# Distances kept in memory by column block and fetched back in sixteen transfers, and all weight splitting placed after the recurrence

**Profile.** One profiled execution on the slowest core, in us unless ns is written; L12 is line 12 of the kernel. 1 busy time (PEld: TensorE's weight loads), 2 busy tenths in 40 slices (PEclk: granted clock), 3 DMA queues, 4 the chain that ended last, 5 costly groups with the idle time before them and its releaser, 6 DMA issues.

```text
span 870.6 us, 16171 instructions
## 1 busy us (share of the span) xinstructions
PE 739.9 (85%) x5740; PEld 583.8 (67%) x5740; DVE 644.0 (74%) x1346; ACT 440.5 (51%) x881; POOL 442.1 (51%) x379
## 2 busy tenths in 40 slices
PE   6860087757768998999999999989889999999998
PEld 4650055524546786678877788778668878878987
DVE  6740278879668889998799989798998797444342
ACT  4850078847435544356454555743446445555533
POOL 6000000000135676679867898677678968443443
PEclk9986599988979999999999999999999999999999
DMA  7777604456601411111111111111022121000000
GB/s 253 176 177 227 145 15 139 137 178 198 218 12 38 134 38 36 51 37 39 36 38 37 38 50 38 28 35 38 25 85 87 37 86 49 1 25 2 25 26 25
DMA packets 67082, 66.53 MB, mean 76 GB/s; under 512 B 13158, under 2 KB 56235, under 8 KB 66748
## 3 DMA queue, kind: packets, MB, share of 16 engines
q1 hardware_dynamic: 66396, 61.09, 24.6%
q10 hardware_dynamic: 608, 4.42, 1.5%
HBM read 51.15 MB, written 12.85 MB: 74 GB/s over the span
## 4 chain that ended last, share of the span: by engine, by line
PE 46%; DVE 18%; issue 6%; POOL 2%; ACT 2%; POOLq 0%; DVEq 0%; ACTq 0%
PE bank L1344 9%; PE bank L1133 7%; PE bank L1134 6%; PE bank L1135 6%; DVE d_acc L1937 4%; PE bank L1332 3%; PE bank L1276 3%; PE bank L1288 2%; DVE d_xc L1954 2%; DVE d_y L1974 2%; PE bank L1405 1%; PE bank L1406 1%; PE bank L1407 1%; DVE d_zs L1947 1%; PE bank L1154 1%
## 5 line engine op out<-in xcount | busy, mean ns | idle before, releaser
L1937 DVE SCALAR_TENSOR_TENSOR d_acc<-bank,cw,d_acc 128x504 f32<-128x504 f32 (+2 forms) x192 | 140.7, 733 | 40.7 <-ACT d_acc L1549 35.6
L1709 POOL TENSOR_TENSOR d_steps<-d_da_s,tri 128x1024 fp32r<-128x1024 f32 x64 | 125.0, 1954 | 24.3 <-DVE d_da_s L1899 24.3
L1344 PE MATMUL bank<-w_out,d_yg 128*128 128x256 f32 x512 | 128.2, 393 | 0.0
L1730 POOL TENSOR_TENSOR d_yg<-d_y,d_zs 128x512 f32<-128x512 f32 x64 | 84.1, 1314 | 85.1 <-DVE d_y L1974 85.0
L1696 POOL MEMSET d_gate<- 128x4 f32 x1 | 0.1, 109 | 205.2 <-POOLq L337 205.2
L1721 POOL TENSOR_TENSOR d_M<-d_decay,d_G 128x512 f32<-128x512 f32 x64 | 87.3, 1364 | 33.2 <-PE bank L1332 19.0
L1344 PEld LDWEIGHTS bank<-w_out,d_yg 128*128 128x128 f32 x512 | 92.5, 190 | 14.4
L1549 ACT ACTIVATE d_acc<-bank,cb,cw 128x512 f32<-128x512 f32 x64 | 49.7, 777 | 82.5 <-PE bank L1135 82.4
L1750 POOL TENSOR_TENSOR d_steps<-d_th,d_steps 128x256 fp32r<-128x256 f32 x72 | 53.0, 757 | 72.2 <-ACT d_steps L1645 70.2
L1740 POOL TENSOR_TENSOR d_accq<-d_accq,d_ysq 128x512 f32<-128x512 f32 x60 | 79.2, 1321 | 0.1
L1133 PE MATMUL bank<-XA,w_in 128*128 128x512 f32 x164 | 70.0, 427 | 10.9 <-DVE d_acc L1937 10.0
(11 more groups left out here) (315 smaller groups left out, 1852.9 us busy)
## 6 DMA issues: line engine op xcount, KB each, us to landing
cr<-in_ctx_dram SPq DMA_DIRECT2D x32, 512.0 KB, 5.3
d_w_tile<-w_low SPq DMA_DIRECT2D x64, 256.0 KB, 2.6
w_raw<-in_L_attn_W_in_dram ACTq DMA_DIRECT2D x2, 2128.0 KB, 13.3
w_low<-a_ct SPq DMA_DIRECT2D x16, 256.0 KB, 2.4
w_in<-e_pair SPq DMA_DIRECT2D x16, 256.0 KB, 3.7
e_pair<-a_ct SPq DMA_DIRECT2D x9, 256.0 KB, 2.5
X<-in_x_dram SPq DMA_DIRECT2D x4, 512.0 KB, 7.8
cr<-in_L_ffn_W_dram SPq DMA_DIRECT2D x16, 128.0 KB, 2.5
```

Of the source, the lines that this page charges most:

```text
L1344: mm = pe.matmul((p_o0, p_o1)[t // 2][:, half(t)], lhsT=yg[:, i % 2, P * t:P * t + P], rhs=w_out[:, c, :], start=(c == 0 and t % 2 == 0), ...
L1709: pool.tensor_tensor(steps[:, i % 2], da_s[:, g % 2, :, 2 * c:2 * c + 2].rearrange("p q (h o) -> p q h o", o=1).broadcast_to([P, 2 * GT, 2 ...
L1730: pool.tensor_tensor(yg[:, i % 2], y1[:, i % 2], zs[:, i % RING], ALU.mult).then_inc(sm["yg_done"], 1)
L1937: ins = v.scalar_tensor_tensor(a, p_x[:, :].rearrange(AL, t=T)[:, :, 0:T - back], cw[:, i % CT, k:k + 1], a, ALU.mult, ALU.add)
```

**Timings so far.**

| what | value |
|---|---|
| time, median of 3 | 874.19 us (873.47 to 875.95) |
| the profiled execution: its time, its span | 872.41 us, 870.6 us |
| busy PE, DVE, ACT, POOL | 739.9, 644.0, 440.5, 442.1 us |
| mean granted TensorE clock | 0.943 of full speed |
| DMA moved | 66.53 MB, mean 76 GB/s |

**Task.**

```python
D = sqrt(maximum(aa + bb - 2.0 * small @ large.T, 0.0))     # small: context (256 x 256), large: LN(x) (64 x 256)
r = d_ij + jnp.minimum(jnp.minimum(up, left), diag)          # recurrence over all (i, j)
choice = jnp.argmin(jnp.stack([cd, cu, cl]))                 # path back from (T1-1, T2-1)
expanded = zeros((T_large, d)).at[j_idx].add(small[i_idx])   # rows of the context gathered along the path
...
x = x + align(ctx, LN(x))
x = x + mamba2(LN(x), W_in, conv_w, ..., norm_w, W_out)
x = x + moe(LN(x), gate_W, W1, W2, Ws1, Ws2, ...)            # 8 experts and a shared one
```

**Change tried.** Distances lie in memory as (block, item, row, 64 columns), so that a store writes pieces of 64 numbers and a transfer back reads 16 rows of 64 numbers in one stretch. All 16 tiles go through memory; after the last store, 16 transfers (4 quarters of the rows x 4 blocks, half on the queue of SP, half on that of ACT) bring them back, and the recurrence waits quarter by quarter. No weight piece is split within the recurrence (AHEAD = 0): all 26 are split after it. The first context tiles for the second block are loaded between the stores of pieces, and the scaling of `w_out` by `nw` moves to the start of the second block.

```diff
@@ -76,12 +76,12 @@
     x_rows = x.rearrange("b t d -> (b t) d").rearrange("(n p) d -> p n d", p=P)
     out_rows = out.rearrange("b t d -> (b t) d").rearrange("(n p) d -> p n d", p=P)
     ctx_tiles = ctx_rows.rearrange("b (h p) d -> p b h d", p=P)
-    dist = nc.dram_tensor("distances", (NB, T, S), F32, kind="Internal").ap()
+    dist = nc.dram_tensor("distances", (BLOCKS, NB, T, BI), F32, kind="Internal").ap()
 
     w_low = nc.dram_tensor("w_low", (CT, P, 2, KC, P), F32, kind="Internal").ap()
 
     e_pair = nc.dram_tensor("e_pair", (E + 1, 2, P, 2, D), F32, kind="Internal").ap()
-    dist_rows = dist.rearrange("b j i -> (b j) i")
+    dist_rows = dist.rearrange("g b j i -> (b j) g i")
 
     with ExitStack() as ctx:
         def sb(name, shape, dt=F32):
@@ -289,6 +289,8 @@
                 c, o = piece_columns(i)
                 return w_raw[:, c, o:o + PIECE], w_in[:, c, o:o + PIECE], lower
 
+            AHEAD = 0
+
             def piece_columns(i):
 
                 k = i - E - 1
@@ -319,20 +321,18 @@
                     tiles(it)
                 tiles(a_it - 1, last=True)
 
-            def copy_rows(engine, n, blocks):
+            quarter = T // 4
+
+            def reload(engine, q, blocks):
 
                 for g in blocks:
-                    for b in range(PAIR):
-                        row = 32 * QUAD[g] + n * PAIR + b
-                        engine.dma_start(Dk[row:row + 1, CHUNK * g:CHUNK * g + T, :],
-                                         ds[T * b:T * b + T, n % 2, BI * g:BI * g + BI]).then_inc(dist_in[g], 16)
+                    first = CHUNK * g + quarter * q
+                    engine.dma_start(Dk[32 * QUAD[g]:32 * QUAD[g] + 32, first:first + quarter, :],
+                                     dist[g, :, quarter * q:quarter * q + quarter, :]).then_inc(dist_in[q], 16)
 
             def stores_before(n, par):
 
                 return (n - par) * 8
-
-            groups = ((0, 5), (5, 10), (10, NT - 2))
-            straight = NT - groups[-1][1]
 
             with nc.Block() as block:
                 @block.gpsimd
@@ -443,15 +443,8 @@
                     def store(n):
 
                         sp.wait_ge(a_root, n + 1)
-                        sp.dma_start(dist_rows[n * P:n * P + P, :], ds[:, n % 2, :]).then_inc(dist_out[n % 2], 16)
-
-                    def reload(first, end):
-
-                        for par in range(2):
-                            sp.wait_ge(dist_out[par], 16 * len(range(par, end, 2)))
-                        for g in range(BLOCKS):
-                            sp.dma_start(Dk[32 * QUAD[g] + PAIR * first:32 * QUAD[g] + PAIR * end, CHUNK * g:CHUNK * g + T, :],
-                                         dist[PAIR * first:PAIR * end, :, BI * g:BI * g + BI]).then_inc(dist_in[g], 16)
+                        sp.dma_start(dist_rows[n * P:n * P + P], ds[:, n % 2, :].rearrange("p (g i) -> p g i", g=BLOCKS)
+                                     ).then_inc(dist_out[n % 2], 16)
 
 
                     tokens(0)
@@ -465,14 +458,11 @@
                     for n in range(NT):
                         if n + CR < NT:
                             load(n + CR)
-                        if n < NT - straight:
-                            store(n)
-                        else:
-                            sp.wait_ge(a_root, n + 1)
-                            copy_rows(sp, n, range(BLOCKS) if n < NT - 1 else range(2))
-                        for first, end in groups:
-                            if n == end + (0 if end == NT - straight else 1):
-                                reload(first, end)
+                        store(n)
+                    for par in range(2):
+                        sp.wait_ge(dist_out[par], 16 * NT // 2)
+                    for q in range(4):
+                        reload(sp, q, range(2))
 
                     def look_ups(c, n):
                         sp.wait_ge(b_step, c + n)
@@ -504,7 +494,6 @@
                             sp.dma_start(w_low[first:first + PIECE // P, :, which, c, :].rearrange("u p n -> p u n"),
                                          lower.rearrange("p (u n) -> p u n", n=P)).then_inc(low_out[i % 4], 16)
 
-                    sp.wait_ge(a_root, NT)
                     for e in range(E + 1):
                         load_expert(e)
                     sp.wait_ge(s_const, 1)
@@ -512,15 +501,14 @@
                     for c in range(0, CHUNKS - 1, 2):
                         next(small, None)
                         look_ups(c, 2)
-                        if c // 2 >= 1:
-                            store_piece(c // 2 - 1)
                     look_ups(CHUNKS - 1, 1)
-                    store_piece(E)
-                    sp.wait_ge(up_out[0], 16 * (E + 1))
-                    for k in range(CR):
-                        sp.dma_start(cr[:, k], ctx_tiles[:, PAIR * k:PAIR * k + PAIR]).then_inc(ctx_in[k], 16)
-                    for i in range(E + 1, PIECES):
+                    for i in range(AHEAD, PIECES):
                         store_piece(i)
+                        if i == E + 2:
+                            sp.wait_ge(up_out[0], 16 * (E + 1))
+                        if i >= E + 2 and (i - E) % 3 == 2 and i < E + 2 + 3 * CR:
+                            k = (i - E - 2) // 3
+                            sp.dma_start(cr[:, k], ctx_tiles[:, PAIR * k:PAIR * k + PAIR]).then_inc(ctx_in[k], 16)
                     for k in range(4):
                         sp.wait_ge(low_out[k], 16 * sum(low_stores(i) for i in range(k, PIECES, 4)))
                     sp.wait_ge(s_w, 16 * N_W)
@@ -637,8 +625,8 @@
 
                     for s in range(SLOTS):
                         k, r = divmod(s, CHUNK)
-                        if r == 0 and k < BLOCKS:
-                            v.wait_ge(dist_in[k], 16 * (len(groups) + straight * PAIR))
+                        if s % quarter == 0 and s < T:
+                            v.wait_ge(dist_in[s // quarter], 16 * BLOCKS)
                         if s:
                             v.wait_ge(b_scan, s)
                         if s >= CHUNK and s % HALF == 0:
@@ -734,8 +722,10 @@
                         act.activation(ds[:, par, :], dd[:, par, :], ACT.Sqrt).then_inc(a_root, 1)
 
                     ahead(act, fetch, root)
-                    act.wait_ge(a_root, NT)
-                    copy_rows(act, NT - 1, range(2, BLOCKS))
+                    for par in range(2):
+                        act.wait_ge(dist_out[par], 16 * NT // 2)
+                    for q in range(4):
+                        reload(act, q, range(2, BLOCKS))
 
 
                     def upper_half(i):
@@ -802,11 +792,9 @@
                             code(k - 1)
                         if 2 * k + 1 < SLOTS // HALF - HALF:
                             edges(2 * k + 1)
-                        if k // 2 <= E:
-                            (upper_half, lower_half)[k % 2](k // 2)
                     carry(CHUNKS - 2)
-                    upper_half(E + 1)
-                    for i in range(E + 1, PIECES):
+                    upper_half(AHEAD)
+                    for i in range(AHEAD, PIECES):
                         if i + 1 < PIECES:
                             upper_half(i + 1)
                         lower_half(i)
@@ -815,16 +803,13 @@
                     act.wait_ge(s_w, 16 * N_W)
                     act.wait_ge(w_turned, 1)
                     turned = bank[3][:, :].rearrange("p (r c) -> p r c", c=32)
-                    act.activation(nw[:, :], turned[:, TAPS + 1, 0:CT], ACT.Copy).then_inc(w_turned, 1)
+                    act.activation(nw[:, :], turned[:, TAPS + 1, 0:CT], ACT.Copy)
                     act.activation(cw[:, :, :], turned[:, 0:TAPS, 0:CT].rearrange("p k c -> p c k"), ACT.Copy, scale=0.5)
                     act.activation(cw_bc[:, :].rearrange("p (k o) -> p k o", o=1), turned[:, 0:TAPS, CT:CT + 1], ACT.Copy, scale=0.5)
                     act.activation(cb[:, :], turned[:, TAPS, 0:CT], ACT.Copy, scale=0.5)
                     act.activation(cb_bc[:, :], turned[:, TAPS, CT:CT + 1], ACT.Copy, scale=0.5)
                     act.activation(b_1[:, :], turned[:, TAPS + 2, 0:E + 1], ACT.Copy)
                     act.activation(d_ch[:, :], turned[:, TAPS + 3, 0:CT], ACT.Copy)
-                    act.wait_ge(w_turned, 2)
-                    for c in range(CT):
-                        act.activation(w_out[:, c, :], w_out[:, c, :], ACT.Copy, scale=nw[:, c:c + 1])
                     act.activation(a_exp[:, :], a_exp[:, :], ACT.Exp)
 
                 @block.tensor
@@ -929,10 +914,8 @@
                         if k >= 1:
                             differences(k - 1)
                             combine(k - 1)
-                        if k // 2 <= E:
-                            (raw_part, upper_part)[k % 2](k // 2)
-                    raw_part(E + 1)
-                    for i in range(E + 1, PIECES):
+                    raw_part(AHEAD)
```

(3 more changed lines are left out.)

**Forecast.** The prediction took VectorE's serial distances, recurrence and look-ups to set the first block's end. Gains of 25.5 us (18 us earlier start plus 7.5 us stop) + 2 - 5, about 23 us, gave 851 us, range 841 to 861.

**After the run.** The edit saved 5.0% of the run time.

The changed kernel takes 830.19 us (827.40 to 831.53, 4 runs) beside 873.83 us for the kernel before (871.66 to 875.95): ratio 0.9497, 95% interval 0.9462 to 0.9531. It is 43.6 us faster, about twice the forecast gain; 851 us, with a range of 841 to 861 us, was too slow.

The account below looks back on a forecast made before the run.

Parts of the forecast that it names:

- the sign: Whole kernel: the change makes it faster, chance 0.95; within 0.3% 0.02, slower 0.03.
- the two causes: First block, VectorE: idle 30.90 us awaiting transfers into Dk, and a 7.51 us stop from ScalarE behind the first weight piece.
- the main term: Between distances and recurrence: the recurrence starts at 80 us instead of 98.3, gaining 18 us.
- Small stores: While distances are computed: stores in pieces of 64 numbers load the queues; allowed for in the recurrence start at 80 us.
- The stop of 7.5 us: Inside the recurrence: the stop from ScalarE goes entirely, as no weight piece stands in its way; 7.5 us gained.
- The zero counted for the rest of the recurrence: Recurrence: taking out pieces gives at most some 5 us over 70, a falling clock could take it back; counted 0.
- The wait for the path's last table: End of the path: its last table comes some 2 us earlier, with no piece's store ahead in the queue.
- The 5 us lost at the end: End of first block: nine more pieces' transfers, some 18 us, mostly covered by slack; w_out scaling leaves; 5 us lost.
- The strongest way to the other side: Recurrence: TensorE at half clock, about 1 us more in 18 chunks; small stores and late pieces 10 us dearer: about 879 us.

**Why the prediction was wrong: the sign and the two causes were right, the main term was half its size.**

**The main cause.** The recurrence starts 34.25 us earlier (64.04 instead of 98.29 us), and its stop of 7.51 us at the first weight piece is gone; the stretch from its start to the first look-up is 13.5 us shorter in all. The earlier start comes from fetching the distances only after the last store, in sixteen transfers of which four must have landed; the shorter stretch from having no weight piece in the recurrence. Each part alone is worth much less: with the new way of the distances and the old place of the pieces the kernel took 855.5 us, with the pieces moved and the distances as before 862.52 us (the kernel before, measured beside them, 871.71 us), savings of 16.2 and 9.2 us, beside 43.6 us for both. With the distances alone changed, the recurrence stopped for 22.45 us at its first weight piece, waiting for expert weights; with neither part that stop was 7.51 us. So taking the pieces out saves 14.9 us more once the recurrence starts early, most of the 18 us by which the whole exceeds its parts.

**The step that failed: "I let the recurrence start at 80 us, not 98.3: 18 us gained."** The term measured 34.25 us. It took the last distances at about 71.1 us as fixed and sized only the wait behind them. But the distances were themselves held up by the fetches among them: the roots, which end the distances, waited 13.5 us for their stores. With no fetch there the last root ended at 57.21 us, 13.9 us earlier; the other 2 us of the shortfall are the wait behind it, 6.83 us where the prediction allowed 8.9. With two groups of fetches put back in, in long stretches, the last root ended at 64.4 us: about half of the delay comes with these fetches in that form too, the other half with the short pieces. The row with 5.24 us of idle time ahead of the last roots showed this delay, and the prediction used only its end.

**The wait behind the last root** fell from 27.19 to 6.83 us. Both kernels want a quarter of the distances before the first step: before, one block of 64 columns, whose last copies stood in SP's queue behind the last group of fetches (15.33 us to issue); after, the first 16 rows, which are fetched first. `W_in`, issued ahead of that last group, made 6.7 us of the gap: in the kernel before with `W_in` issued later it was 20.5 us, and SP issued the group in 5.95 us. The rest lies in the order of the transfers, in the issue of the group and in the copies of single rows. How it splits between these was not tried.

**Small stores were feared for nothing.** The prediction let stores in pieces of 64 numbers load the queues. They landed in a median of 3.1 us, and in 3.2 us where the changed kernel stored whole rows; the recurrence started at 64.04 and 64.7 us with the two layouts. The layout by block gave the start 0.7 us (and the span 3.8 us in all); the order of the transfers did the work.

**The stop of 7.5 us went entirely, as predicted.** The zero counted for the rest of the recurrence was low: 4.9 us came, most of it from the wait for codes, which fell from 4.4 to 0.7 us. (The prediction said at most some 5; its own row, 3.4 of 32 us idle, makes 7.4 over 70.) TensorE's granted clock did not fall without the pieces (0.95 over the recurrence, 0.92 before). The wait for the path's last table shrank by 1.1 us, where 2 were counted.

**The 5 us lost at the end were right in size (5.4 us), and in cause at most in part.** The prediction blamed the transfers of nine more weight pieces beside the look-ups (some 18 us, by its figures 18.8, most of it covered by slack). The last thing that the block waited for was 24 matmuls that hold TensorE's clock and start behind the last piece: they ran from 173.00 to 180.38 us, where before they ran from 213.58 to 219.45 us, within the look-ups. Without them the gap between path and second block fell from 7.95 to 3.04 us. The transfers can have put off the start of these matmuls: they were busy (0.87 of the time at 268 GB/s from the first look-up to the second block), and ScalarE waited 5.0 us in all, in four stops, for stores of pieces to land (waits of the changed kernel between 134 and 173.1 us: in total, times, longest):

```profile
ACT a_ct L745 <- DMA w_low<-a_ct: 5.0, 4, 1.6
```

How much of the 5.4 us goes back to that was not tried.

**The strongest way to the other side**, TensorE at half clock in the recurrence and dear stores, did not come about: the granted clock there was 0.95, and the small stores landed in 3.1 us.

**What to carry to other kernels.**

A time at which a stage ends is no constant when the change takes transfers out of that stage: look first at what held the stage itself up, here the 13.5 us of roots waiting for their stores behind fetches. And before a later start of a chain is credited as gained, ask which other input it then outruns: starting the recurrence 34 us earlier alone lengthened its next stop from 7.5 to 22.45 us. Work that only fills time (matmuls that hold a clock) has to be placed again when the work in front of it moves.

**What the runs showed of the hardware that had not been expected.**

Stores of 128 KB in pieces of 256 bytes landed as soon as those in pieces of 1024 bytes: a median of 3.1 and 3.2 us. Fetches of 128 KB in pieces of 256 bytes were a little slower than those in stretches of 4 KB: a median of 6.9 instead of 5.9 us to landing, 6.17 instead of 3.59 us for SP to issue its eight, and a start of the recurrence 0.7 us later. The Trainium skill, page "DMA: Bandwidth & Descriptors", section "Specifications", gives 512 bytes as the least size for full rate; the stores of these runs show no such loss, the fetches a small one.

Transfers issued by one engine slowed those of the other: in the kernel before, with `W_in` (issued by ScalarE) moved behind SP's last fetch, the gap from last root to recurrence fell from 27.2 to 20.5 us, and SP issued its last four fetches in 5.95 us instead of 15.33. The Trainium skill, page "DMA: Bandwidth & Descriptors", section "Issuing engines are not separate DMA queues", says that transfers run on the same DMA engines whichever engine issued them; this run agrees.

The 24 matmuls took 7.38 us, not the 5.87 us of before. In the windows of the changed kernel the granted clock (the last but two of the columns) is 0.64 of full speed in their first half and 0.91 in their second, after a short pause (0.97 us) of TensorE. Narrower windows show its two levels: it stays at full speed (2.4 GHz) at first, falls to half (1.2 GHz) while the matmuls run, and comes back before they end:

```profile
173.00:176.80 3.80, 3.80 (x11) 3.04 (x12) 0.00 (x0) 2.83 (x10) 0.00 (x0) 0.64 0.26 74
176.80:180.60 3.80, 3.58 (x14) 2.49 (x13) 0.00 (x0) 0.00 (x0) 0.00 (x0) 0.91 0.00 0
...
173.00:173.75 0.75, 0.75 (x3) 0.64 (x4) 0.00 (x0) 0.75 (x2) 0.00 (x0) 1.00 1.03 296
...
174.50:175.25 0.75, 0.75 (x4) 0.56 (x3) 0.00 (x0) 0.75 (x1) 0.00 (x0) 0.50 0.00 0
...
177.50:178.25 0.75, 0.75 (x5) 0.61 (x4) 0.00 (x0) 0.00 (x0) 0.00 (x0) 1.00 0.00 0
```

The pause alone does not explain the fall: with the pieces moved and the distances as before, the same matmuls followed a pause of 0.70 us, kept a granted clock of 1.00 and took 5.84 us. The cause stays open.
